# Attention kernel: q/k reloads as sixteen-row DMAs, and v stores ahead of the last two quads in the prologue

**Profiler page.** The page is one execution under the profiler, slowest core; times in us unless marked ns, Lnnn a source line. Parts: engine busy times, 40 slices in busy tenths (PEclk is TensorE's granted clock), DMA queues, the critical chain, the costliest instruction groups (busy, mean ns, idle before and its releaser), DMA issues. The chain is left out here.

```text
span 4798.6 us, 74984 instructions
## 1 busy us (share of the span) xinstructions
PE 3591.1 (75%) x20578; PEld 1811.6 (38%) x20578; DVE 2884.2 (60%) x5580; ACT 1911.7 (40%) x3907; POOL 1928.9 (40%) x2024
## 2 busy tenths in 40 slices
PE   3287878787878787888879797978797978423555
PEld 2133434343434343444434343434343433202333
DVE  2175757575757575757666665657575757277443
ACT  1044544444444444454535363535353535200111
POOL 5125253525252535352525253434343441104776
PEclk8688999898999899998999898999899999756777
DMA  2102222222222222222222222222222121202333
GB/s 63 62 17 87 73 87 74 83 78 71 77 78 83 76 85 75 84 73 84 67 79 77 81 67 90 65 92 67 90 67 91 60 90 59 103 0 85 110 109 93
DMA packets 253015, 365.87 MB, mean 76 GB/s; under 512 B 84027, under 2 KB 186027, under 8 KB 240208
## 3 DMA queue, kind: packets, MB, share of 16 engines
q1 hardware_dynamic: 236240, 321.91, 21.0%
q0 software_dynamic: 16384, 39.09, 2.8%
HBM read 219.04 MB, written 151.58 MB: 77 GB/s over the span
## 5 line engine op out<-in xcount | busy, mean ns | idle before, releaser
L786 ACT ACTIVATE PR<-ES 128x512 f32<-128x512 f32 (+2 forms) x2688 | 1337.4, 539 | 1544.1 <-PE ES L619 1536.1
L1079 DVE TENSOR_REDUCE mx<-MX 128x1 f32<-128x512 f32 (+3 forms) x2432 | 1528.8, 656 | 634.3 <-PE MX L653 397.5
L650 PE MATMUL MX<-KS,QS 96*128 96x512 bf16 (+3 forms) x3072 | 986.0, 345 | 525.9 <-DVE mx L1079 450.0
L902 POOL TENSOR_SCALAR_AFFINE_SELECT PR<-PR 128x512 f32<-128x512 f32 x512 | 341.6, 667 | 1701.8 <-ACT PR L786 1698.5
L619 PE MATMUL ES<-QS,KS 99*128 99x512 bf16 (+3 forms) x3072 | 968.2, 341 | 69.0 <-issue 51.5
L637 PE MATMUL OB<-PR,VS 128*32 128x512 f32 (+3 forms) x6144 | 708.9, 535 | 36.2 <-POOL PR L902 36.1
L650 PEld LDWEIGHTS MX<-KS,QS 96*128 96x128 bf16 x3072 | 305.3, 100 | 1139.4 <-DVE mx L1079 816.7
L619 PEld LDWEIGHTS ES<-QS,KS 99*128 99x128 bf16 x3072 | 296.4, 101 | 331.4 <-issue 138.1
L653 PE MATMUL MX<-causal,ident 128*128 128x128 bf16 x2048 | 417.1, 228 | 0.0
L1181 DVE TENSOR_TENSOR vrow<-SH,vm_bias 128x512 f32<-128x512 f32 x128 | 88.4, 690 | 502.0 <-DMA vmem<-vrow 422.5
L727 PE MATMUL SH<-feat,earlier 128*128 128x288 f32 x512 | 189.6, 453 | 119.0 <-DVE vrow L1181 90.4
(11 more groups left out here) (150 smaller groups left out, 4872.3 us busy)
## 6 DMA issues: line engine op xcount, KB each, us to landing
parts_d<-parts SPq DMA_DIRECT2D x64, 768.0 KB, 4.1
vmem<-vrow SPq DMA_DIRECT2D x128, 256.0 KB, 4.1
QS<-parts_d SPq DMA_DIRECT2D x64, 384.0 KB
KS<-parts_d SPq DMA_DIRECT2D x64, 384.0 KB
xh<-in_x SPq DMA_DIRECT2D x16, 1024.0 KB, 6.3
QS<-parts_d SPq DMA_DIRECT2D x64, 256.0 KB
KS<-parts_d SPq DMA_DIRECT2D x64, 256.0 KB
VS<-vmem SPq DMA_DIRECT2D x64, 256.0 KB, 3.0
```

The lines of the kernel that those rows point to most:

```text
L650: mm = nc.tensor.matmul(MX[:, c % 2, w * x:w * x + w], QS[0:SROWS, q, h0 + x, P * i:P * i + P], KS[0:SROWS, q, h0 + x, s0:s0 + w], start=T ...
L786: nc.scalar.activation(PR[:, n % 3, h0:h0 + nh, 0:w], src, ACT.Exp).then_inc(s_exp, 1)
L902: nc.gpsimd.affine_select(out=block_, in_=block_, compare_op=ALU.is_ge, fill=0.0, base=0, pattern=[[0, 4], [1, P]], channel_multiplier=-1) ...
L1079: nc.vector.tensor_reduce(mx[:, h0:h0 + nh, i, s0 // HALF], MX[:, c % 2, 0:nh * w].rearrange("p (a b) -> p a b", b=w), AX, ALU.max)\
```

**Timings so far.**

- time, median of 3 runs: 4817.09 us (4801.58 to 4823.35)
- the profiled execution, its span: 4798.6 us
- TensorE (PE) busy: 3591.1 us, 75%
- VectorE (DVE) busy: 2884.2 us, 60%
- GpSimd (POOL), ScalarE (ACT) busy: 40%, 40%
- DMA queue of SyncE: 236240 packets, 321.91 MB, 21.0% of 16 engines
- VectorE idle before L1181, by the store `vmem<-vrow`: 422.5 us
- TensorE idle before `MX` (L650), by the load `KS<-parts_d`: 70.6 us in 15 waits

**Computes.**

```python
qkv = (x @ qkv_w.T + qkv_b).reshape(B, T, 3, H, dh)
q, k, v = ...
scores = jnp.einsum('bhtd,bhsd->bhts', q, k) * scale
scores = jnp.where(causal, -jnp.inf, scores)
attn = jax.nn.softmax(scores, axis=-1)
seq_out = jnp.einsum('bhts,bhsd->bhtd', attn, v)
mem_val = x @ memv_w.T + memv_b
return (seq_out + gated * mem_val) @ out_w.T + out_b
```

**Modification.**

`load_quad` issues twelve DMAs instead of six: for each of the six pairs of parts one for q and one for k, 16 partitions each. Before, it issued loads of 48, 32 and 16 partitions, the q ones with a leading dimension of stride zero (the same part to several groups of 16 partitions), the k ones with the part as leading dimension. The bytes are the same. In the prologue the loads of quads 0 and 1 are issued between the stores of the parts, then the v stores, the first v load and the first row of maxima, and behind them quads 2 and 3. The count that TensorE waits for (L645) is adapted. The lines of the file move up by 17 in part of it, as empty lines at its top are dropped.

```diff
-RUNS = [(0, 3), (3, 2), (5, 1)]
...
-                for at, n in RUNS:
-                    dst = slice(DH * at, DH * at + DH * n)
+                for at in range(len(Q_PART)):
+                    dst = slice(DH * at, DH * at + DH)
                     q = parts_d[b, Q_PART[at], 64 * g:64 * g + 64, :].rearrange("(d h) t -> d (h t)", h=4)
-                    k = parts_d[b, 0:n, D + 64 * g:D + 64 * g + 64, :].rearrange("k (d h) t -> k d (h t)", h=4)
-                    sp.dma_start(QS[dst, g, :, :], q.unsqueeze(0).broadcast_to([n, DH, 4 * T])).then_inc(s_load[g], 16)
+                    k = parts_d[b, K_PART[at], D + 64 * g:D + 64 * g + 64, :].rearrange("(d h) t -> d (h t)", h=4)
+                    sp.dma_start(QS[dst, g, :, :], q).then_inc(s_load[g], 16)
                     sp.dma_start(KS[dst, g, :, :], k).then_inc(s_load[g], 16)
...
                 load_x(0)
-                for k in range(4):
-                    store_parts(0, k)
-                for g in range(QUADS):
-                    load_quad(0, g)
+                store_parts(0, 0)
+                store_parts(0, 1)
+                load_quad(0, 0)
+                store_parts(0, 2)
+                store_parts(0, 3)
+                load_quad(0, 1)
                 for i in range(NT):
                     store_v(0, i)
                 load_v(0, 0, first=True)
                 max_rows(0, 0)
+                load_quad(0, 2)
+                load_quad(0, 3)
...
                 if c == 0:
-                    pe.wait_ge(s_load[q], 96 * (b + 1))
+                    pe.wait_ge(s_load[q], 32 * len(Q_PART) * (b + 1))
```

**After the run.** The kernel now needs 9.3% less time.

| | before | after |
|---|---|---|
| time, median of 4 runs | 4817.72 us (4801.58 to 4823.35) | 4371.61 us (4368.52 to 4376.43) |
| ratio, 95% interval | | 0.9073 [0.9054, 0.9092] |
| profiled execution, its span | 4798.6 us | 4374.7 us |
| TensorE busy | 3591.1 us, 75% | 3552.3 us, 81% |
| DMA queue of SyncE | 321.91 MB, 21.0% of 16 engines | 321.95 MB, 34.4% |

The change makes the kernel 9.3% faster.

What follows compares the result with a forecast made beforehand. The prediction took the kernel to wait, where the change acts, for transfers using few of sixteen DMA engines. 4817 - 78 (prologue) + 5 (late x load) - 300 (batches) = 4444, given as 4440 us, between 4350 and 4540.

Steps and rivals of the forecast that it cites:

- The main cause: Quad loads in the prologue: DMA share 0.21 at 79 GB/s, about three engines of sixteen, so a quad takes some 22 us.
- The path from a slow load to TensorE: Each batch: v-row store queues behind a quad load, VectorE waits, TensorE loses 14.8 us; the KS load itself costs 6.0.
- What a batch loses: Each batch: waits of 14.8 and 6.0 us plus an estimated 4 us from the lower granted clock, together about 25 us.
- The prologue: Before the batches: TensorE's 90.4 us idle behind v stores falls to about 12 with two fast quads ahead, 78 saved.
- The giveback: Prologue: the two late quads delay the load of the next x by some 15 us and may give back 5.
- I count on four fifths: 300: Over 15 batches: of 370 us gained, only 300 counted, as other engines catch up behind the stalls.
- a quad should take 7 to 10 us: Quad loads written as 16-row loads: 7 to 10 us each, set partly by twelve issues of some 0.4 to 0.65 us.
- The way to the other side: Batches: no faster rows, 24 added issues delay stores, 154 us lost; prologue saves about 45; 4925 us; chance slower 0.02.

**Why the prediction was right, and what it sized wrongly.**

The forecast was 4440 us, between 4350 and 4540; measured were 4371.61 us against 4817.72, a ratio of 0.9073 [0.9054, 0.9092].

**The main cause: the outermost count of a load sets how many DMA engines carry it, and the old loads had 3 and 2.** With 16 there, v stores and the k load no longer hold up the engines, and a batch took 222.6 us instead of 247.3. The prediction read the cause from a DMA share of 0.21 while nothing but quad loads ran, and the runs bear it out from three sides. With six DMAs a quad as before but the row index (16) outermost in the source, the kernel took 4358.86 us. With the change's twelve DMAs but an outermost count of 2 it took 5089.28 us, at a DMA share of 0.13; with 4 it took 4458.39 us, at 0.26. The Trainium skill, page "DMA: Bandwidth & Descriptors", section "Why a DMA increments its semaphore by 16 and not by 1", says that the number of engines is the largest up to 16 that divides the slowest dimension of both sides. The traces agree: 0.13 and 0.26 are two and four engines of sixteen.

**The path from a slow load to TensorE.** The prediction had it so: a v store queues behind the loads, VectorE waits for its v-row buffer, so no maxima are reduced and TensorE stands; and one wait for the k load itself. Right: VectorE's idle time by the v stores fell from 422.5 us in 31 waits to 17.1 in one, and TensorE's wait for the k load from 70.6 us to none.

**What a batch loses.** The prediction counted 20.8 us of waits (14.8 behind VectorE, 6.0 for the k load) and an estimated 4 us for the lower granted clock behind them, 25 together. Right in both parts: over 13 batches TensorE's idle time fell by 20.7 us a batch and its busy time by 3.9, at a mean granted clock of 0.96 in place of 0.92, and the batch by 24.7. Within the waits the split was a little off: 16.6 us behind VectorE and 4.6 for the k load.

**The prologue.** Forecast: TensorE's stand of 90.4 us behind the v store falls to about 12, 78 us saved, and the delayed load of the next x gives back 5. Measured: it falls to 13.7 us, and the first maxima start 77 us earlier (159.9 us instead of 237.1, by the matmuls). The giveback was sized too small: VectorE waited 11.9 us for x, and TensorE behind it 12.5. Reordering alone, with the slow loads kept, gave a ratio of 0.9953, as 38.7 us went to the wait for x. The 16-row loads alone, in the old order, gave 4398.55 us. Up to the start of the second batch the order alone won 19.8 us, the loads alone 67.5 and both 89.5, so the two parts nearly add up.

**The step that failed: "I count on four fifths: 300".** The prediction had worked out 370 us for 15 batches, and then took a fifth off for other engines that would catch up behind the stalls. No such discount showed. All 15 batches come to about 365 us: the 423.9 us between the traces, less 77 of the prologue, plus 12.5 lost to the late load of x and 5.5 in the expert stage. Without the discount the prediction's sum is 4817 - 78 + 5 - 370 = 4374 us. That this is so near the measured 4371.61 is luck in part: it is a gain of 443 us, and the traces account for 423.9. The other 22 us between the medians are there because the profiled execution of before was shorter than its median and that of after a little longer, and no trace explains them.

**A term that was wrong with little harm: "a quad should take 7 to 10 us".** It took some 14 us: with the old order of the prologue four quads and the v store behind them landed in 56.4 us. Sixteen rows into sixteen neighbouring partitions kept all engines busy at 7.3 GB/s each. With the same loads to every sixth partition the engines moved 205 GB/s, not 118, a quad took 8.5 us, and the kernel with the old prologue took 4367.47 us instead of 4398.55. The estimate came from one microsecond of the trace at 238 GB/s, a burst of two loads, and not from a queue of them. In the steady batch it made no difference, 223.0 us with the slow quads and 222.6 with the quick ones, as 14 us a quad is soon enough; in the prologue it shows. The Trainium skill, page "SBUF — State Buffer", section "Door 1: The DMA port swizzle (why `[64,N]` ≈ `[32,N]`)", says that partitions 0 to 15 reach four of sixteen ports and gives 104 GB/s for them, measured with 1 MiB. The trace's 118 to 124 GB/s, for loads of 128 KB one after the other, are 13 to 19% above that.

**The way to the other side.** The prediction's rival was that sixteen rows at once move no faster and that 24 more issues a batch, at 0.4 us, delay every store behind them. Neither appeared. A quad took 14 us instead of 22, and six DMAs and twelve give the same batch, 222.6 us. The added issues cost less than the rival took for them, too: one short issue took 0.37 us in the batches, one wide issue of the kernel with the row outermost some 0.57, so that two quads were issued in 12.1 us and 10.5.

**What to carry to other kernels.**

Read the DMA share of a stretch in which only one kind of transfer runs: here it told how many engines carried it (0.13 for two, 0.21 for three and two, 0.26 for four). A share that low beside an idle TensorE points to a load whose outermost count wants to be changed. Where the consumer does not care for the order of the rows, as with a sum over them, the row index can be put outermost in the source without more DMAs, and where something waits for the loads, the rows of one load are better spread over far partitions: that moved the prologue here, and not the batches. Do not take a share off a stall for engines that "catch up" unless a row shows the next limit behind it; here 20.7 of the 20.8 us of waits read in one batch came back in a batch, in the mean of 13.

**What the runs showed of the hardware.**

- A busy DMA engine is not an engine at its rate. For the same 322 MB, SyncE's queue took 21.0% of sixteen engines over the run with the old loads, 34.4% with sixteen neighbouring partitions, 29.2% with the six wide loads and 23.3% with the rows apart.
- The issue of a 16-row load took 0.42 us in the prologue with neighbouring partitions, 0.59 us with partitions six apart, and 0.61 us with a source of two nested row counts.
- Into sixteen neighbouring partitions, sixteen engines moved 118 to 124 GB/s, little more than the 107 GB/s of four; two moved 52. The same loads to every sixth partition moved 205 GB/s.
- With the old loads the issue of a load could take 14 us in SyncE's queue and hold all that was to be issued behind it; with sixteen engines for each load no such issue took over 1.93 us.
